# A four-layer graph and mixture-of-experts stack: one stacked product for the output bias, part of the LSTM biases in ScalarE, the edge softmax by scans, one-hot products in fp32r halves, another order

### What does this kernel compute?

```python
x = x + L0_gnn(layernorm(x), adj); x = x + L0_ffn(layernorm(x))
x = x + L1_gnn(layernorm(x), adj); x = x + L1_ffn(layernorm(x))
x = x + L2_gnn(layernorm(x), adj); x = x + L2_ffn(layernorm(x))
x = x + L3_gnn(layernorm(x), adj); x = x + L3_ffn(layernorm(x))

# L1_gnn: two graph convolutions, then for p = 1..4 an LSTM over windows of p steps:
g = x_t @ Wih.T + h @ Whh.T + bias          # gates i, f, g, o
# L1_ffn adds the tokens (the normed x) to the mixture, L2_ffn takes a layernorm of tokens + mixture
# L2_gnn, 256 edges (src, dst), 4 heads:
e = einsum('behd,hd->beh', leaky_relu(Xq[:, src] + Xq[:, dst], 0.2), a) + log(A0[src, dst] + eps)
attn = softmax of e over the edges of one src
Y = segment_sum(attn[..., None] * Xv[:, dst], src);  return Y @ W_out.T
# mixture of experts: out = sum_e combine_e * (act(x @ w1_e + b1_e) @ w2_e + b2_e)
```

### What does the change do?

- The high and low halves of the output-bias rows are stacked in one matrix (`rows`, the low half at row 32), and the routing weights stand three times beside each other: one product instead of two.
- In the second layer GpSimd adds the tokens to `x`; the two identity products of its mixture go. In the third they stay.
- LSTM: for p = 1 ScalarE adds the bias in its Tanh. For p > 1 a bias product covers the first step's columns for two gates and the later steps' columns for the other two; ScalarE adds the rest.
- Edge attention: scores come out of TensorE with edges along the columns (16 rows of heads and graphs). The max and the sum over a source's edges are each a scan forward and a scan back on VectorE; their transposes and node products go. The one-hot matrices are fp32r, and query and values are split in halves, so each f32 product becomes two fp32r ones.
- The fixed order (`TURNS`) is another one, and the filler products are 67 instead of 65.

```diff
-                dve.tensor_copy(self.high[first:first + MOST, :], self.raw).then_inc(self.step, 1)
+                dve.tensor_copy(self.rows[first:first + MOST, :], self.raw).then_inc(self.step, 1)
         if t == 2:
-            dve.wait_ge(self.step, self.before + 4)
-            dve.tensor_tensor(self.low[0:MOST, :], self.raw, self.high[self.same, :].bitcast(F32), ALU.subtract)\
+            dve.wait_ge(self.step, self.before + 3)
+            dve.tensor_tensor(self.rows[self.LOW:self.LOW + MOST, :], self.raw, self.rows[self.same, :].bitcast(F32), ALU.subtract)\
...
+    def pool(self, pool, t):
+        if t == 1 and self.added:
+            x = self.chip.group(self.norm.g)
+            self.norm.wait_xn(pool)
+            pool.tensor_tensor(x, x, self.side.xn[:, :], ALU.add).then_inc(self.added, 1)
...
-            for half in (mix.biases.high, mix.biases.low):
-                pe.matmul(bank, half[:, :], chip.own_weights[mix.g][:, :], start=(half is mix.biases.high), stop=False)
-            if mix.layer.residual != "plain":
+                chip.edges.adj_sums.wait_taken(pe)
+            pe.matmul(bank, mix.biases.rows[:, :], chip.own_weights[mix.g][:, :], start=True, stop=False)
+            if mix.layer.residual == "layernorm":
...
+    def bias_by_pe(self, j, first):
+
+        return self.p > 1 and (j in (self.O, self.F) if first else j in (self.G, self.I))
 
     def high_products(self, pe, gates, first, last):
         for j in gates:
+            biased = self.bias_by_pe(j, first)
+            if biased:
+                column = self.column(j)
+                pe.matmul(self.bank(j, first, last), self.chip.lstm_bias_rows[:, :],
+                          self.chip.lstm_selector[:, column:column + 1].to_broadcast([P, (last - first) * self.width]),
+                          start=True, stop=False, skip_group_check=True)
             for w_half in range(2):
                 pe.matmul(self.bank(j, first, last), self.weight(0, w_half, j),
-                          self.inputs[0][:, first * self.width:last * self.width], start=False, stop=False,
-                          skip_group_check=True)
+                          self.inputs[0][:, first * self.width:last * self.width], start=(w_half == 0 and not biased),
+                          stop=False, skip_group_check=True)
...
+                    act.activation(self.value(first), self.bank(first), ACT.Tanh, bias=self.bias(first)).then_inc(self.taken, 1)
                     continue
                 banks = self.side.psum[:, first * COLS:(first + count) * COLS].rearrange("h (j c) -> h j c", j=count)
                 values = self.values[first // 2][:, :].rearrange("h (j c) -> h j c", j=2)[:, 0:count, 0:self.width]
                 banks = banks[:, :, s * self.width:(s + 1) * self.width]
                 if s and n == 0:
 
-                    act.activation(self.value(self.G), self.bank(self.G, s, s + 1), ACT.Tanh)
-                    act.activation(self.gate_of(s, self.I), self.bank(self.I, s, s + 1), ACT.Tanh).then_inc(self.taken, 1)
+                    act.activation(self.value(self.G), self.bank(self.G, s, s + 1), ACT.Tanh, bias=self.bias(self.G))
+                    act.activation(self.gate_of(s, self.I), self.bank(self.I, s, s + 1), ACT.Tanh, bias=self.bias(self.I))\
+                        .then_inc(self.taken, 1)
...
+            pool.tensor_tensor(table.both_r[:, :], table.at_src, table.at_dst, ALU.add).then_inc(table.both_ready, 1)
+            pool.tensor_copy(table.dst_r[:, :], table.at_dst).then_inc(table.both_ready, 1)
...
-            self.queried.wait_taken(pe)
+            pe.wait_ge(self.query_high, self.n + 1)
             pe.wait_ge(table.both_ready, 1)
-            for i, fill in enumerate(self.sums):
-                fill.wait_free(pe)
-                for b in range(2):
-                    mm = pe.matmul(fill.psum[:, b * EDGES:(b + 1) * EDGES], tile_of(self.query, 2 * i + b),
-                                   table.at_both, start=True, stop=True)
-                mm.then_inc(fill.filled, 1)
+            for b in range(2):
+                for half, query in enumerate(self.query):
+                    for i, fill in enumerate(self.sums):
+                        if b == half == 0:
+                            fill.wait_free(pe)
+                        if b == i == 0 and half:
+                            self.queried.wait_taken(pe)
+                        mm = pe.matmul(fill.psum[:, b * EDGES:(b + 1) * EDGES], tile_of(query, 2 * i + b), table.both_r[:, :],
+                                       start=(half == 0), stop=(half == 1))
+                        if b and half:
+                            mm.then_inc(fill.filled, 1)
...
-                for e in range(ET):
-                    at = (b % 2) * EDGES + e * P
-                    column = (e * GB + b) * HEADS
-                    mm = pe.matmul(self.scored.psum[:, column:column + HEADS], self.leaky[b // 2][:, at:at + P],
-                                   table.heads[:, :], start=True, stop=True)
+                at = (b % 2) * EDGES
+                mm = pe.matmul(self.scored.psum[0:ROWS, 0:EDGES], table.heads[:, b * ROWS:(b + 1) * ROWS],
...
-            self.turned_scores.wait_free(pe)
-            for e in range(ET):
-                mm = pe.transpose(self.turned_scores.psum[0:ROWS, e * P:(e + 1) * P], self.score[:, e, :], ident)
-            mm.then_inc(self.turned_scores.filled, 1)
-        if t == 11:
-            pe.wait_ge(self.step, self.at(1))
+        if t == 10:
+            self.valued.wait_taken(pe)
+            pe.wait_ge(table.both_ready, 2)
+            for e, fill in enumerate(self.at_edge):
+                fill.wait_free(pe)
+                for half, values in enumerate(self.values):
+                    mm = pe.matmul(fill.psum[:, :], tile_of(table.dst_r, e), values[:, :], start=(half == 0), stop=(half == 1))
+                mm.then_inc(fill.filled, 1)
+        if t == 13:
+            self.wait_step(pe, self.SHARED)
             self.turned_back.wait_free(pe)
             for e in range(ET):
-                mm = pe.transpose(self.turned_back.psum[:, e * ROWS:(e + 1) * ROWS], self.running[:, e * P:(e + 1) * P],
+                mm = pe.transpose(self.turned_back.psum[:, e * ROWS:(e + 1) * ROWS], self.rows[:, e * P:(e + 1) * P],
                                   ident[0:ROWS, 0:ROWS])
             mm.then_inc(self.turned_back.filled, 1)
...
-        if t == 13:
-
-            self.turned_back.wait_taken(pe)
-            self.of_node.wait_free(pe)
-            for e in range(ET):
-                mm = pe.matmul(self.of_node.psum[:, 0:ROWS], table.last_t[:, e, :], self.running_t[:, e, :],
-                               start=(e == 0), stop=(e == ET - 1))
-            mm.then_inc(self.of_node.filled, 1)
-        if t == 15:
-            self.of_node.wait_taken(pe)
-            self.to_edges(pe, self.of_edge)
-        if t == 17:
-            pe.wait_ge(self.exp_ready, self.n + 1)
-            self.sum_node.wait_free(pe)
-            for e in range(ET):
-                mm = pe.matmul(self.sum_node.psum[:, 0:ROWS], table.src_t[:, e, :], self.shifted[:, e, :], start=(e == 0),
-                               stop=(e == ET - 1))
-            mm.then_inc(self.sum_node.filled, 1)
-            for e, fill in enumerate(self.at_edge):
-                if e == 0:
-
-                    fill.wait_free(pe)
-                    self.valued.wait_taken(pe)
-                    pe.matmul(fill.psum[:, :], tile_of(table.at_dst, e), self.values[:, :], start=True, stop=True)\
-                        .then_inc(fill.filled, 1)
-        if t == 19:
-            self.sum_node.wait_taken(pe)
-            self.to_edges(pe, self.sum_edge)
-            fill = self.at_edge[1]
-            fill.wait_free(pe)
-            pe.matmul(fill.psum[:, :], tile_of(table.at_dst, 1), self.values[:, :], start=True, stop=True)\
-                .then_inc(fill.filled, 1)
...
+    def low_half(self, dve, halves, fill, high_ready):
+        dve.wait_ge(high_ready, self.n + 1)
+        dve.tensor_tensor(halves[1][:, :], fill.psum[:, :], halves[0][:, :].bitcast(F32), ALU.subtract).then_inc(fill.taken, 1)
...
-            for e in range(ET):
-                op = dve.tensor_scalar(self.score[:, e, :], self.scored.psum[:, e * ROWS:(e + 1) * ROWS],
-                                       table.log_adj[:, e:e + 1], None, ALU.add)
-            op.then_inc(self.scored.taken, 1)
-        if t == 10:
-
-            self.turned_scores.wait_filled(dve)
-            dve.tensor_copy(self.rows, self.turned_scores.psum[0:ROWS, 0:EDGES]).then_inc(self.turned_scores.taken, 1)
-            self.turned_scores.wait_taken(dve)
-            dve.tensor_tensor_scan(self.running, table.restart[0:ROWS, :], self.rows, FAR, ALU.add, ALU.max)\
+            dve.tensor_tensor(self.rows, self.scored.psum[0:ROWS, 0:EDGES], table.log_adj[0:ROWS, :], ALU.add)\
+                .then_inc(self.scored.taken, 1)
```

(104 more changed lines are left out.)

162 lines of the change are left out of this document (65 added, 97 removed).

### What does the profiler show before the change?

One profiled execution on the slowest core, in us unless ns is written; L12 is line 12 of the kernel. 1 busy time (PEld: TensorE's weight loads), 2 busy tenths in 40 slices (PEclk: granted clock), 3 DMA queues, 4 the chain that ended last, 5 costly groups with the idle time before them and its releaser, 6 DMA issues.

```text
span 451.0 us, 8542 instructions; the slowest of 8 cores (447.3 to 451.0 us)
## 1 busy us (share of the span) xinstructions
PE 413.1 (92%) x2014; PEld 330.0 (73%) x2014; DVE 339.2 (75%) x882; ACT 313.1 (69%) x631; POOL 189.1 (42%) x171
## 2 busy tenths in 40 slices
PE   2868999999999986899799899999999999899997
PEld 1756778887888775778578577788878877578885
DVE  3787998998867757666756547888888887788764
ACT  2257887887577575787486366658867565599884
POOL 3043557455322322112425212556546667343563
PEclk9996999999999999999999989999999999899999
DMA  7950310021100391000200003335363310030501
GB/s 216 334 188 4 112 44 11 1 95 43 31 1 1 102 309 57 1 1 2 94 2 0 1 1 97 70 56 156 31 157 75 70 49 0 3 94 4 164 25 47
DMA packets 11121, 31.01 MB, mean 69 GB/s; under 512 B 1281, under 2 KB 1921, under 8 KB 9410
## 3 DMA queue, kind: packets, MB, share of 16 engines
q1 hardware_dynamic: 11074, 30.47, 24.3%
HBM read 29.81 MB, written 0.66 MB: 68 GB/s over the span
## 4 chain that ended last, share of the span: by engine, by line
PE 74%; DVE 10%; issue 5%; ACT 4%; DMA 4%; POOL 1%; DVEq 1%; ACTq 0%; SPq 0%; POOLq 0%
PE group_psum L948 9%; PE group_psum L1175 8%; PE group_psum L1177 8%; PE group_psum L1176 8%; PE group_psum L949 8%; PE group_psum L950 8%; PE group_psum L1422 2%; DMA small_high<-group_rows 1%; PE group_psum L1428 1%; DMA small_raw<-group_rows 1%; PE group_psum L735 1%; PE group_psum L2003 1%; PE group_psum L2010 1%; PE group_psum L570 1%; PE group_psum L1415 1%
## 5 line engine op out<-in xcount | busy, mean ns | idle before, releaser
L1132 POOL TENSOR_TENSOR group_hid_low<-group_work,group_hid_high 128x512 fp32r<-128x512 f32 x88 | 123.2, 1403 | 155.5 <-ACT group_hid_high L1115 155.3
L1115 ACT ACTIVATE group_hid_high<-group_work 128x512 fp32r<-128x512 f32 x176 | 107.2, 626 | 23.4 <-DVE group_work L1102 17.4
L1065 ACT ACTIVATE group_psum<-group_psum,constants 128x512 f32<-128x512 f32 x80 | 52.2, 655 | 30.4 <-PE group_psum L950 29.9
L948 PE MATMUL group_psum<-tokens_high,big_high 128*128 128x512 f32 x128 | 53.8, 421 | 2.9 <-DVE group_work L1099 2.0
L1175 PE MATMUL group_psum<-group_hid_high,big_high 128*128 128x512 f32 x128 | 52.0, 406 | 0.0
L949 PE MATMUL group_psum<-tokens_low,big_high 128*128 128x512 f32 x128 | 50.9, 398 | 0.0
L950 PE MATMUL group_psum<-tokens_high,big_low 128*128 128x512 f32 x128 | 50.9, 398 | 0.0
L1177 PE MATMUL group_psum<-group_hid_high,big_low 128*128 128x512 f32 x128 | 50.7, 396 | 0.0
L1176 PE MATMUL group_psum<-group_hid_low,big_high 128*128 128x512 f32 x128 | 50.5, 394 | 0.0
L1130 DVE SCALAR_TENSOR_TENSOR group_hid_low<-group_work,group_hid_high 128x512 fp32r<-128x512 f32 x56 | 46.1, 827 | 1.3 <-ACT group_hid_high L1115 1.3
L549 POOL TENSOR_TENSOR group_rstd<-group_var_eps,norm_minus_half 128x4 f32<-128x4 f32 x16 | 17.0, 1063 | 57.4 <-DVE group_minus_mean L526 57.4
(11 more groups left out here) (291 smaller groups left out, 957.9 us busy)
## 6 DMA issues: line engine op xcount, KB each, us to landing
big_raw<-in_experts SPq DMA_DIRECT2D x8, 1024.0 KB, 12.8
small_raw<-group_rows SPq DMA_DIRECT2D x27, 256.0 KB, 5.2
small_high<-group_rows SPq DMA_DIRECT2D x27, 256.0 KB, 4.3
mid_raw<-in_lstm SPq DMA_DIRECT2D x2, 1024.0 KB, 22.2
mid_raw<-in_experts SPq DMA_DIRECT2D x2, 1024.0 KB, 7.1
small_raw<-in_experts SPq DMA_DIRECT2D x1, 1024.0 KB, 4.9
constants<-in_constants SPq DMA_DIRECT2D x1, 972.5 KB, 8.2
x_all<-in_x SPq DMA_DIRECT2D x2, 256.0 KB, 5.8
```

The lines of the kernel that those rows point to most:

```text
L948: pe.matmul(bank, w.high[:, mix.first(k)], high_x, start=True, stop=False)
L1065: act.activation(mix.raw_hidden(k), mix.product(k), mix.layer.act, bias=mix.bias(k)).then_inc(mix.hid_ready, 1)
L1115: act.activation(mix.halves(k)[0], mix.hidden(k), ACT.Relu if mix.rectified[k] else ACT.Copy).then_inc(mix.high_ready, 1)
L1132: return engine.tensor_tensor(low, mix.hidden(k), high.bitcast(F32), ALU.subtract)
```

### How fast was the old version?

| what | before |
| --- | --- |
| time, median of 3 runs (lowest to highest) | 452.09 us (451.89 to 453.78) |
| the profiled execution: time, span of the slowest core | 452.57 us, 451.0 us |
| TensorE products busy | 413.1 us (92%), x2014 |
| VectorE / ScalarE / GpSimd busy | 339.2 / 313.1 / 189.1 us |
| share of TensorE in the chain that ended last | 74% |
| filler products (x65) | 22.4 us busy |
| 16 DMA engines, mean | 69 GB/s |

### What was expected?

TensorE was taken to set the pace, except where short serial stages leave it without products. The terms sum to 13 us less TensorE work; half is given back, leaving 6.5 us: 445.5 us, range 440 to 451 us.

### Did it help?

Change in run time: +1.6%.

| what | before | after |
| --- | --- | --- |
| time, median of 6 runs (lowest to highest) | 452.37 us (451.59 to 457.18) | 460.40 us (457.86 to 463.06) |
| spans of the eight cores, profiled execution | 447.3 to 451.0 us | 451.6 to 457.4 us |
| TensorE products busy | 413.1 us, x2014 | 406.6 us, x1942 |
| VectorE busy | 339.2 us | 353.3 us |
| TensorE / VectorE / issue in the chain that ended last | 74% / 10% / 5% | 62% / 16% / 10% |

The ratio of after to before is 1.0155, with a 95% interval of 1.0098 to 1.0213: slower by about 7 us, where 6.5 us faster was forecast.

A forecast was written before the change was run, and what follows sets the result against it.

The forecast's parts named there:

- the gain of 6.5 us: Whole kernel: of 13 us less TensorE work, half given back to waits and idle stretches, leaving 6.5 us.
- the terms of the sum: TensorE work removed: output bias 1.9 us, identities 0.9, LSTM biases 3.5, edge attentions 7.2; fillers add 0.5; 13 us in all.
- That VectorE's chain would stay about even: Edge attention: three further scans at 0.68 us and low halves of query and values, against equally long TensorE round trips replaced.
- The forecast's rival on the slower side: Four scans hold VectorE 2.7 us, delaying the other group; new order's layer-change waits cost over 13 us: 455 us, chance 0.07.
- That what is taken off TensorE comes back: Whole kernel: removed TensorE work returns as time where TensorE is saturated, partly lost where it waits for a serial chain.
- the LSTM's biases: LSTM: of 30 bias products, about 7 us, six go whole and 24 keep about half their columns; some 3.5 us go.
- The output bias and identities: Output bias's low half, 8 products, 1.9 us; two identity products per second-layer mixture, 4 products, 0.9 us.
- The edge products: Two edge attentions: cheaper fp32r products, and transposes and small products of max and sum gone; 3.6 us each, 7.2 in all.
- The order: Whole kernel: two more filler products cost 0.5 us; the new order itself appears only in the rival, as waits at layer changes.

### Why was the prediction wrong?

The main cause of the measured outcome: VectorE's rows of 16 partitions by 256 columns in the edge softmax hold up the other group's mixture, and TensorE's clock falls behind the wait. With the scans, the reciprocal and the last multiply on 32 columns instead of 256 the kernel took 452.9 and 454.2 us, where the whole change takes 457.9 to 463.1. Even so it is no faster than the kernel before (451.5 to 452.6 beside it), where 445.5 was forecast: the gain of 6.5 us is missing too, and the bullets on the terms of the sum say what is known of it.

- **That VectorE's chain would stay about even** is the step that failed; nothing was charged for it. The forecast counted three more scans at 0.68 us and called the round trips that they replace as long. As a chain of latency that is near: from the scores to the shares back on 128 partitions it took 13.3 us before and 14.2 after. But VectorE also scales the other group's hidden tiles, and there occupancy counts: 7.9 us in the first attention instead of 2.7. The forecast left out the reciprocal, which grew from 128x32 at 0.36 us to 16x256 at 1.73 us, and the multiply, from 0.19 to 0.98; these two hold up TensorE for 2.9 us. With the reciprocal replaced by a copy the kernel took 454.4 to 456.5 us, and with the division done on 128x32 454.5 to 456.2; in both that wait is 0.9 us, on every core.
- **The clock wasn't priced.** Behind that wait the slowest core's granted clock falls to 0.52 over 5 us, and products cost 0.43 instead of 0.23 us. With six rows at 32 columns it stays at 1.00 on all cores. The forecast's rival on the slower side had half of this: scans that delay the other group's scaling, with four scans at 2.7 us where eight rows take 7.9. Its other half, costly waits opened by the new order, doesn't show: at 51 us the kernels in the new order are 3.5 to 4.0 us ahead. Slower by over 0.5% was given 0.07.
- **That what is taken off TensorE comes back** failed for the LSTM's biases, 3.5 us of the sum (by its own price six products whole and half of 24 are 4.1). With the output-bias, identity and LSTM parts alone, in the order of before, the kernel took 457.3 and 457.9 us, against 451.5 to 452.6 of before; with the 30 bias products issued again it took 453.5 to 454.7. In that order less TensorE work made it slower: the granted clock over 175 to 200 us fell to 0.80 or 0.86 on five cores, and with the products back it is 0.93 or 1.00 on all. The whole change, in its own order, has 0.93 or 1.00 there too, and its lead over the kernel before is 4.8 us at 150 and at 212 us. So this loss isn't part of the measured outcome; what the term is worth in the new order wasn't measured by itself.
- **The output bias and identities**, 2.8 us of the sum, left no visible gain: with these and the LSTM parts alone the mixtures' products start 0.1 us ahead of the kernel before in the first layer and at most 0.5 before the LSTM, by the median of the cores. Both kernels with these parts, with the 30 bias products and without, lose 1.6 to 1.8 us between 212 and 267 us; why stays open.
- **The edge products**, 7.2 us of the sum: one price was right (four fp32r products 0.91 us for 0.92), one too low (eight narrow ones 1.27 us for 0.95). With the softmax rows on 32 columns the lead over the kernel before grows from 2.5 to 5.2 us across both attentions (228 to 297 us), in another order; so less than half of it shows even then.
- **The order** was in no term of the sum, beyond 0.5 us for two more fillers. With its fillers it is worth 4 us in the first 50 us: at 51 us the four kernels measured in the new order are 3.5 to 4.0 us ahead of the kernel before, and the three with part or all of the change in the old order 0.2 to 0.7. The whole change in the old order, its steps mapped by hand, took 476.8 to 480.2 us. The measured time hides a loss of about 7 us from the softmax rows behind a gain of 4 us at the start, so the forecast missed by less than its steps did, and that was luck.

### What carries over to other kernels?

Before work moves to an engine that feeds the bottleneck, add up its rows as occupancy in the stretch where they will run, by their shape: a f32 reciprocal of 16x256 takes five times one of 128x32 with the same elements. Ask of each product that leaves TensorE whether it stood in a gap: there it may be what keeps the clock up, and its removal can cost time; whether it does depends on the order, as here it did in one and not in the other. A gain in one stage and a loss in another show only when the two kernels are lined up product by product.

### What did the runs show of the hardware?

- VectorE's time for a reciprocal goes by columns, not by elements: 0.33 us for 16x32, 0.34 to 0.36 for 128x32 and 1.73 for 16x256, which has as many elements as 128x32 (those of 128x32 read PSUM; 6.2 ns for each further column). The scan takes 0.21 us for 16x32 and 0.68 for 16x256 (2.1 ns). The Trainium skill ("VectorE: DVE Perf Modes", First, the fixed hardware budget) says that the reciprocal is an iterative divide; the rows show it three times as dear per column as the scan.
- The same scan takes 0.68 us or up to 1.76 us, each of them equal on all cores to about 1%. The long ones stand beside GpSimd's instructions (timeline of core 1, kernel after):

```profile
237.58 1.66 POOL L452 TENSOR_TENSOR big_low<-big_raw,big_high 128x512 fp32r<-128x512 f32 x1
238.09 0.65 DVE L1109 TENSOR_TENSOR group_work<-group_work,group_psum 128x512 f32<-128x512 f32 x1
...
242.75 1.29 POOL L1139 TENSOR_TENSOR group_hid_low<-group_work,group_hid_high 128x512 fp32r<-128x512 f32 x1 [3.51 <-ACT group_hid_high L1122]
...
243.01 1.58 DVE L1935 TENSOR_TENSOR_SCAN group_work<-edge_kept,group_work 16x256 f32<-16x256 f32 x1
```

  The scan ends 0.55 us after GpSimd's instruction, near its own length alone; the one at 238.67 us ends 0.54 us after the GpSimd instruction of 237.58. The Trainium skill ("SBUF — State Buffer", SBUF: two separate sides) has GpSimd and a VectorE instruction with two SBUF inputs take turns on a shared pair of ports, each for a whole instruction. The rows agree: the scaling at 238.09 us, with one of its inputs from PSUM, takes 0.65 us inside GpSimd's 1.66, and the reciprocal, with one input, 1.73 us in both attentions. The multiply takes 0.98 us beside GpSimd and 0.41 without it. So of the 7.9 us of softmax rows some 2.2 us are this: by their lengths alone (four scans at 0.68, three rows at 0.41, the reciprocal) they are 5.7 us.
